# Output projection of token groups 1 to 3 as split products, with context one chunk earlier

**Profile.** One profiled execution on the slowest core, in us unless ns is written; L12 is line 12 of the kernel. 1 busy time (PEld: TensorE's weight loads), 2 busy tenths in 40 slices (PEclk: granted clock), 3 DMA queues, 4 the chain that ended last, 5 costly groups with the idle time before them and its releaser, 6 DMA issues.

```text
span 109.6 us, 2388 instructions
## 1 busy us (share of the span) xinstructions
PE 104.2 (95%) x777; PEld 97.5 (89%) x777; DVE 71.4 (65%) x171; ACT 53.9 (49%) x143; POOL 50.9 (46%) x72
## 2 busy tenths in 40 slices
PE   5999789999999998999999999999999999999990
PEld 4886477769999988999999999999999999999990
DVE  0377878895856997399949945998574354666311
ACT  3154949997886244314882272155623622444300
POOL 1017494999999736204247352052342310555500
PEclk9999999999999999999999999999999999999999
DMA  3969999500000000000020000000200000200011
GB/s 56 296 202 334 421 416 425 214 9 0 0 3 0 6 0 0 0 0 6 0 96 3 0 6 0 3 0 24 71 6 0 0 3 6 96 0 0 0 48 48
DMA packets 3420, 7.66 MB, mean 70 GB/s; under 512 B 593, under 2 KB 1617, under 8 KB 3409
## 3 DMA queue, kind: packets, MB, share of 16 engines
q1 hardware_dynamic: 3120, 7.25, 18.0%
q10 hardware_dynamic: 288, 0.27, 1.1%
HBM read 6.47 MB, written 1.05 MB: 69 GB/s over the span
## 4 chain that ended last, share of the span: by engine, by line
PE 57%; DVE 0%; issue 0%
PE ps_gu L403 31%; PE ps_a L283 3%; PE ps_a L281 3%; PE ps_a L282 3%; PE ps_d L281 3%; PE ps_d L282 3%; PE ps_d L283 3%; PE ps_a L366 2%; PE ps_s L339 2%; PE ps_t L376 2%; PE ps_s L376 2%; PE ps_t L385 1%; PE ps_t L352 1%; DVE xk L720 0%
## 5 line engine op out<-in xcount | busy, mean ns | idle before, releaser
L1030 POOL TENSOR_TENSOR hf_l<-hf,hf_h 128x256 fp32r<-128x256 f32 x32 | 25.3, 795 | 41.2 <-ACT hf_h L916 41.2
L403 PE MATMUL ps_gu<-h_h,wgu_h 128*128 128x256 f32 x128 | 27.2, 293 | 0.0
L403 PE MATMUL ps_gu<-h_l,wgu_h 128*128 128x256 f32 x128 | 25.8, 282 | 0.0
L403 PE MATMUL ps_gu<-h_h,wgu_l 128*128 128x256 f32 x128 | 25.7, 282 | 0.0
L909 ACT ACTIVATE th<-ps_gu 128x256 f32<-128x256 f32 x32 | 12.3, 384 | 24.1 <-PE ps_gu L403 23.9
L700 DVE SCALAR_TENSOR_TENSOR sg<-th,ps_gu 128x256 f32<-128x256 f32 x32 | 13.4, 418 | 14.0 <-ACT th L909 13.6
L403 PEld LDWEIGHTS ps_gu<-h_h,wgu_h 128*128 128x128 f32 x128 | 19.9, 189 | 0.7 <-ACT h_h L889 0.5
L403 PEld LDWEIGHTS ps_gu<-h_h,wgu_l 128*128 128x128 f32 x128 | 19.7, 189 | 0.0
L403 PEld LDWEIGHTS ps_gu<-h_l,wgu_h 128*128 128x128 f32 x128 | 19.7, 189 | 0.0
L916 ACT ACTIVATE hf_h<-hf 128x256 fp32r<-128x256 f32 x32 | 13.2, 412 | 8.9 <-DVE hf L709 8.9
L709 DVE TENSOR_TENSOR hf<-sg,ps_gu 128x256 f32<-128x256 f32 x32 | 13.4, 419 | 0.9
(11 more groups left out here) (145 smaller groups left out, 187.5 us busy)
## 6 DMA issues: line engine op xcount, KB each, us to landing
wgu<-in_w_gu SPq DMA_DIRECT2D x4, 512.0 KB, 9.2
xk<-in_x_tok SPq DMA_DIRECT2D x2, 512.0 KB, 9.2
wd<-in_w_d SPq DMA_DIRECT2D x2, 512.0 KB, 11.0
out_x<-xk SPq DMA_DIRECT2D x3, 256.0 KB, 2.1
pb<-in_pack_b SPq DMA_DIRECT2D x1, 576.0 KB, 6.9
xt<-in_xT SPq DMA_DIRECT2D x1, 512.0 KB, 7.7
wqkv<-in_w_qkv SPq DMA_DIRECT2D x1, 320.0 KB, 4.7
pa<-in_pack_a SPq DMA_DIRECT2D x1, 288.0 KB, 2.9
```

The costliest lines, as they stand in the source:

```text
L403: mm = pe.matmul(ps_gu[:, n % RING, part, :], w[:, m, span(part * KH + k, 1, P)], h[:, k, :], start=(step == 0 and k == 0), stop=(step == ...
L1030: pool.tensor_tensor(hf_l[:, m], hf[:, m], hf_h[:, m].bitcast(F32), ALU.subtract).then_inc(hf_lo, 1)
```

**Timings so far.**

| | before |
|---|---|
| three runs | 110.9, 110.97, 112.28 us |
| the profiled execution: its time, its span | 111.45 us, 109.6 us |
| granted TensorE clock, mean | 1.000 |
| busy: TensorE | 104.2 us (95%) |
| busy: VectorE | 71.4 us (65%) |
| busy: ScalarE | 53.9 us (49%) |
| busy: GpSimd | 50.9 us (46%) |
| TensorE's waits after 20 us: start of `down(0, 0, 4, 7)`; first `turn_x` on `xn` | 0.3 us; 0.3 us |

**Task.**

```python
h = ada_rms(x, cond, ln1_w, ln1_tw)
q, k, v = rope(h @ Wq.T), rope(h @ Wk.T), h @ Wv.T
ctx = softmax(q @ k.T / sqrt(32)) @ v
x = x + ctx @ Wo.T                                    # the projection
h = ada_rms(x, cond, ln2_w, ln2_tw)
out = x + (silu(h @ Wg.T) * (h @ Wu.T)) @ Wd.T        # 1024 hidden channels, 8 chunks of 128
```

**Patch.** In groups 1 to 3 the projection takes three fp32r products for each fp32 one, as the gated layers do. ScalarE makes the high and VectorE the low part of the turned context (once a group) and of Wo (once). In TensorE's list the transposes of the probabilities come one chunk earlier (behind chunk 3) and so does context (behind chunk 4); in VectorE's list the three operations on context come ahead of `gated(g, 5)`; in ScalarE's the copy of the turned probabilities comes ahead of `high_hidden(g, 2)` and `squares_1`. Of the low down weights of chunks 4 to 7, VectorE makes 4 and 5 behind chunk 3, GpSimd 6 and 7 behind its sixth low hidden part.

```diff
# TensorE
@@ def project
+                if g:
+                    pe.wait_ge(ctxT_lo, CT * g)
+                    pe.wait_ge(wo_lo, 1)
                 for c in range(c0, c0 + n):
                     for j in range(HG):
-                        mm = pe.matmul(bank_p(g, c), ctxT[:, c * HG + j, :], wo[:, j, :],
-                                       start=(j == 0), stop=(j == HG - 1))
+                        i, first, last = c * HG + j, j == 0, j == HG - 1
+                        if g:
+                            mm = split_products(pe, bank_p(g, c), ctxT_h[:, i, :], ctxT_l[:, i, :], wo_h[:, j, :],
+                                                wo_l[:, j, :], first, last)
+                        else:
+                            mm = pe.matmul(bank_p(g, c), ctxT[:, i, :], wo[:, j, :], start=first, stop=last)
@@ def down
-                    pe.wait_ge(wd_lo[m // 4], 1)
+                    pe.wait_ge(wd_lo[max(m // 2 - 1, 0)], 1)
@@ the groups
                 scores(a, 0, CT)
-                for m in range(2, 5):
-                    gate_up(g, m)
+                gate_up(g, 2)
+                gate_up(g, 3)
                 turn_probs(a, 0, CT)
+                gate_up(g, 4)
+                context(a, 0, CT)
                 gate_up(g, 5)
-                context(a, 0, CT)
                 gate_up(g, 6)
# VectorE
+            def low_ctx(g):
+                dve.wait_ge(ctxT_hi, CT * g)
+                dve.tensor_tensor(ctxT_l[:, :, :], ctxT[:, :, :], ctxT_h[:, :, :].bitcast(F32),
+                                  ALU.subtract).then_inc(ctxT_lo, CT)
+            def low_wo():
+                dve.wait_ge(wo_hi, 1)
+                dve.tensor_tensor(wo_l[:, :, :], wo, wo_h[:, :, :].bitcast(F32), ALU.subtract).then_inc(wo_lo, 1)
-            def low_down(n):
-                sl = slice(4 * n, 4 * n + 4)
+            def low_down():
+                sl = slice(4, 6)
@@ the groups
                 hidden(g, 2)
-                if g:
+                if g == 0:
+                    low_wo()
+                else:
                     for c in range(CT):
                         finish(g - 1, c)
                 gated(g, 3)
                 hidden(g, 3)
+                if g == 0:
+                    low_down()
                 gated(g, 4)
                 hidden(g, 4)
-                gated(g, 5)
-                hidden(g, 5)
                 invert(a, 0, CT)
                 normalise(a, 0, CT)
                 turn_ctx(a, 0, CT)
+                gated(g, 5)
+                hidden(g, 5)
+                low_ctx(a)
                 if b < GROUPS:
                     rotate_b(b)
                 gated(g, 6)
                 add_attention(a, 0)
                 hidden(g, 6)
                 add_attention(a, 1)
-                if g == 0:
-                    low_down(1)
# ScalarE
+            def high_ctx(g):
+                act.wait_ge(ctxT_ready, CT * (g + 1))
+                if g > 1:
+                    act.wait_ge(proj_ready, CT * g)
+                act.activation(ctxT_h[:, :, :], ctxT[:, :, :], ACT.Copy).then_inc(ctxT_hi, CT)
+            def high_wo():
+                act.wait_ge(in_pb, 16)
+                act.activation(wo_h[:, :, :], wo, ACT.Copy).then_inc(wo_hi, 1)
@@ the groups
                 exps(a, 0, CT)
+                if g == 0:
+                    high_wo()
                 tanh(g, 3)
+                copy_probT(a, 0, CT)
                 high_hidden(g, 2)
                 if b < GROUPS:
                     squares_1(b)
                 tanh(g, 4)
-                copy_probT(a, 0, CT)
                 high_hidden(g, 3)
                 tanh(g, 5)
                 high_hidden(g, 4)
+                high_ctx(a)
                 tanh(g, 6)
# GpSimd
-            low_down(0)
+            low_down(0, 4, wd_lo[0])
@@ the groups
                     low_hidden(g, m)
+                    if g == 0 and m == 5:
+                        low_down(6, 8, wd_lo[2])
```

More of the change, by code:

```diff
@@ L127, in block_program @@
         ctxT = sb("ctxT", [P, CT * HG, P])
+        ctxT_h, ctxT_l = sb("ctxT_h", [P, CT * HG, P], F32R), sb("ctxT_l", [P, CT * HG, P], F32R)
+        wo_h, wo_l = sb("wo_h", [P, HG, HIDDEN], F32R), sb("wo_l", [P, HG, HIDDEN], F32R)
         x2 = sb("x2", [P, TILES, HIDDEN + 1])
@@ L163, in block_program @@
         wd_hi = sem("wd_hi")
-        wd_lo = [sem(f"wd_lo{n}") for n in range(2)]
+        wd_lo = [sem(f"wd_lo{n}") for n in range(3)]
         hx_ready = [sem(f"hx_ready{n}") for n in range(2)]
@@ L176, in block_program @@
         ctx_ready, inv_ready, ctxn_ready, ctxT_ready = sem("ctx_ready"), sem("inv_ready"), sem("ctxn_ready"), sem("ctxT_ready")
+        ctxT_hi, ctxT_lo, wo_hi, wo_lo = sem("ctxT_hi"), sem("ctxT_lo"), sem("wo_hi"), sem("wo_lo")
         proj_ready, x2_ready = sem("proj_ready"), sem("x2_ready")
@@ L709, in hidden @@
                 dve.tensor_tensor(hf[:, m], sg[:, n % RING], ps_gu[:, n % RING, 1, :], ALU.mult).then_inc(hf_ready, 1)
-            def low_down(n):
-                sl = slice(4 * n, 4 * n + 4)
-                dve.wait_ge(wd_hi, n + 1)
+            def low_down():
+                sl = slice(4, 6)
+                dve.wait_ge(wd_hi, 2)
                 dve.tensor_tensor(wd_l[:, sl, :], wd[:, sl, :], wd_h[:, sl, :].bitcast(F32),
-                                  ALU.subtract).then_inc(wd_lo[n], 1)
+                                  ALU.subtract).then_inc(wd_lo[1], 1)
             def finish(g, c):
@@ L1060, in low_gu, with low_down @@
                                    ALU.subtract).then_inc(wgu_lo, 1)
-            def low_down(n):
-                sl = slice(4 * n, 4 * n + 4)
-                pool.wait_ge(wd_hi, n + 1)
+            def low_down(m0, m1, split):
+                sl = slice(m0, m1)
+                pool.wait_ge(wd_hi, m0 // 4 + 1)
                 pool.tensor_tensor(wd_l[:, sl, :], wd[:, sl, :], wd_h[:, sl, :].bitcast(F32),
-                                   ALU.subtract).then_inc(wd_lo[n], 1)
+                                   ALU.subtract).then_inc(split, 1)
             pool.memset(half_neg[:, :], -0.5)
```

**Outcome.** Slower: a run takes 0.87% more time than it did.

| | before | after |
|---|---|---|
| median of 22 runs each | 111.44 us | 112.19 us |
| ratio after / before, 95% interval | | 1.0087 [1.0058, 1.0117] |
| the profiled execution: its time, its span | 111.45, 109.6 us | 112.19, 110.4 us |
| busy: TensorE | 104.2 us | 103.7 us |
| busy: VectorE, ScalarE, GpSimd | 71.4, 53.9, 50.9 us | 74.3, 55.8, 51.4 us |

The account below looks back on a forecast made before the run. TensorE, 95% busy, was taken to bound the kernel. Second group +1.0, first 0.0 and third -0.3 made +0.7 us, cut to +0.2 for possible uncounted slack: 111.2 us, no change, range 109.4 to 112.3 us.

Parts of the forecast that it names:

- The worth of the split products: Projection on TensorE: twelve split products take about 1.43 us instead of 1.73, 0.30 us less a group, 0.9 over three.
- The chain to the low context: Second group: VectorE reaches the context operations near 57.5, low context is ready near 60.8, and the wait is 0.6 us.
- The first group: First woven group (g = 0): comes out even, 0.0 us, as its relieved GpSimd makes up for the delay.
- The second group: Group g = 1: loses about 1.0 us; rotate_b behind the low context pushes add_attention and xn back about a microsecond.
- The forecast second wait, for xn: Strongest way to slower: both rotate_b groups wait for low context, then xn, over 1.2 us each; 113.5 us.
- The third group: Third woven group, without squares or rotate_b: gains 0.3 us.
- The discount: Sum of the groups, +0.7 us: half a microsecond of the delays may be uncounted slack, so the forecast is +0.2 us.
- The order of the work: ScalarE puts the probT copy and the squares ahead of the fourth tanh, which starts near 56.2 instead of 55.22.

**Why the prediction failed.**

The forecast was 111.2 us, 0.2 us slower and called no change; measured were 112.19 us and a slowdown of 0.97 us (0.87% [0.58, 1.17] of 111.44). The forecast started from 110.97 us, the median of three runs, which 22 runs put at 111.44. The main cause: the high and low parts of the context hold back VectorE's queue. With the projection plain again and all else of the change kept, the kernel took 110.06 us, 1.3% under the kernel before; with the split products kept but no parts of the context made (context left out of the projection), 109.49 us. Against that last kernel the changed one's three woven groups are 2.73 us longer: 1.84, 0.73 and 0.16 us.

- **The worth of the split products: right.** Forecast were 1.73 - 1.43 = 0.30 us a group. The twelve products run from 61.10 to the gate products' second pair at 62.85, less one pair (0.24) and the 0.08 us by which the first product after a wait delays the next: 1.43 us, 0.30 less than before. Without the context's parts, the stretch from the projection to the next down product was 0.29 or 0.30 us shorter than with the plain projection, in all three groups.
- **The chain to the low context: right in its order, 0.3 us too late.** Forecast for the second group, which started at 46.62 before: VectorE at context's operations near 57.5, low context near 60.8, or 14.2 us after the start, and a wait of about 0.6 us. Measured: 57.49 and 60.85 in a group that started at 46.99, so 13.86 us after the start; and 0.52 us lost at the projection (its first product starts 0.56 us behind the last down product, where products stand 0.12 apart, and the next is 0.08 us late).
- **The first group: wrong, and the step that failed most.** It was to come out even, as "its relieved GpSimd makes up for the delay". It lost 0.71 us. The change relieves VectorE, not GpSimd, which gets one operation more. A relief there was: with a plain projection the new places of the low down weights made the group 0.97 us shorter, and GpSimd's low hidden part behind the second add_attention took 1.27 us instead of 1.73. But with the context's parts the late rotate_b ran at the same time as GpSimd's low down weights, which the prediction had not seen: 2.45 us instead of 0.82, and TensorE waited 1.04 us for a low hidden part. With rotate_b moved behind the second add_attention and all else kept, that wait went and the kernel took 110.54 us, 0.9942 of before.
- **The second group: right in sign, too large.** Forecast were 1.0 us, measured 0.44: 0.52 us at the projection and 0.19 us for the low hidden part of chunk 6, less the 0.30 us of the products. The second add_attention slid by 0.46 us counted from the group's start (62.21 - 46.62 before, 63.04 - 46.99 after), not by a microsecond. The forecast second wait, for xn, did not come: TensorE, held up at the projection, reached the turning of xn 0.42 us later in the group than before, and xn came 0.44 us later. The rows, first before, then after:

```profile
62.21 0.43 DVE L679 TENSOR_TENSOR x<-ps_t,xk 128x256 f32<-128x256 f32 x1
...
64.58 0.91 ACT L858 ACTIVATE xn<-x,rstd 128x256 f32<-128x256 f32 x2 [0.56 <-POOL rstd L1011]
...
65.57 0.63 PE L385 MATMUL ps_t<-pb,xn 128*128 128x128 f32 x4
...
63.04 0.42 DVE L699 TENSOR_TENSOR x<-ps_t,xk 128x256 f32<-128x256 f32 x1
...
65.39 0.91 ACT L882 ACTIVATE xn<-x,rstd 128x256 f32<-128x256 f32 x2 [0.73 <-POOL rstd L1048]
...
66.36 0.66 PE L395 MATMUL ps_t<-pb,xn 128*128 128x128 f32 x4
```

- **The third group: its gain was spent.** Forecast was -0.3 us, measured +0.03. TensorE did save 0.3 us at the projection, but at the group's start it waited for the low part of the second norm's output:

```profile
67.90 0.60 ACT L913 ACTIVATE h_h<-ps_t 128x512 fp32r<-128x512 f32 x1 [1.29 <-issue]
...
68.97 0.69 DVE L711 TENSOR_TENSOR h_l<-ps_t,h_h 128x512 fp32r<-128x512 f32 x1 [1.15 <-ACT h_h L913]
...
69.72 0.50 PE L413 MATMUL ps_gu<-h_l,wgu_h 128*128 128x256 f32 x2
```

  `h_l` began 0.47 us after the end of `h_h`; at the start of the second and the last group, and before the change, it was 0.10 us. That cost TensorE 0.25 us ahead of 69.72 and 0.1 us behind it. A gap of 0.47 or 0.48 us stood in the third group of all four kernels that make the context's parts, and of 0.10 us in the four that don't, the one before among them; its cause is open.
- **The discount: wrong.** The prediction's own terms made +0.7 us; it then took half a microsecond off for slack not counted, and that turned a forecast slowdown into "no change". Slack is the time by which an input is ready before TensorE wants it, and the rows of the second group before the change show little of it: 0.49 us for the turned context, which the sum had used already, and 0.08 us for xn (ready at 65.49, wanted at 65.57). In the first group TensorE waited 0.3 us for xn even before. The terms were near the truth only in sum: the first group was missed by +0.7, the second by -0.6 and the third by +0.3 us.

The order of the work, a suspect too, is cleared: alone, it left each group within 0.03 us of before (0.996 [0.9919, 1.0001]), and with the squares of the next group moved behind the fourth tanh the changed kernel was no faster than the change as it was (1.0077 [1.0027, 1.0126] of before).

**What to carry to other kernels.**

A product made cheaper on the busiest engine by splitting its inputs is paid for in the queues that make the parts: here 0.3 us was won at each of three projections, and the context's parts made the three groups 2.73 us longer. Ask not only when the new part is ready, but what stands behind it in the same queue; an operation with time to spare (rotate_b) belongs behind those that the busiest engine waits for, and moving it alone turned 1.0087 into 0.9942, which is still no better than the plain projection's 0.9873. Ask too what will run beside an operation once it is late. Take slack off a sum only where rows show an input ready ahead of its use, and not counted yet.

**What the runs showed of the hardware.**

The two operations of rotate_b (128x288, two inputs in SBUF) took 0.82 us with the projection plain, when in the first group GpSimd worked beside them only in the last 0.2 us; 1.32 to 1.36 us beside one low hidden part on GpSimd; 1.89 us beside two; and 2.45 us (37.68 to 40.13) beside one low hidden part and the low down weights (38.30 to 39.81). GpSimd's operation on the 128x512 weights took 1.51 us there and 1.27 to 1.29 us where rotate_b did not run beside it.

The Trainium skill, page "SBUF — State Buffer", section "Who interferes with whom", states that a VectorE instruction with two SBUF inputs contends with a GpSimd instruction that reads SBUF. The traces agree: rotate_b took 1.63 us more beside GpSimd than almost alone.
